# Attention on one core: three banks for transposed scores, and small transposes and projections moved into the ring of score slots

## The diff under test

Transposed scores take banks 4, 5 and 7 in turn. Mb, O, Y and PR no longer have a bank: each takes the next slot of the ring of S units, in the order of one list (`attn_plan`) that replaces `timeline` and the counters of bank 7. The S unit beside the T tiles now begins at tile e=1 of one key block and ends at tile e=0 of the next, and the PV comes after tile e=0, one block and a half behind the tiles. Where only one kind of attention runs (`c.og == 2`), O is transposed and normalised once for two quads; the output copies of two quads stand side by side in `osb`. `yb` is doubled, so that two batch rows alternate. Events move: in stages with cross attention Mb goes to tile 10, O to 6, N to 8, Y to 14, PR to 20 of a quad.

```diff
-        yb, yb2 = (arenaB[:, lo:lo + 2 * C].rearrange("p (k c) -> p k c", k=2) for lo in (5504, 5760))
-        yT = arenaB[:, 6016:6272]
+        yb = arenaB[:, 5504:6016].rearrange("p (r k c) -> p r k c", r=2, k=2)
+        yb2 = arenaB[:, 6016:6272].rearrange("p (k c) -> p k c", k=2)
+        yT = arenaB[:, 6272:6528]
...
+            c.og = 2 if c.ns == 1 else 1
...
+            def ring(*name):
+                c.place[name[0:3] if name[0] == "S" else name[0:2]] = len(c.place)
+                ev.append(name)
+
+            def turn_at(q, i):
+                g = q % QUADS
+                if i == c.ma_at and q + 1 < NQ4:
+                    ev.extend(("Ma", q + 1, k) for k in range(c.D_OPS))
+                if i == c.mb_at and q + 1 < NQ4:
+                    ring("Mb", q + 1)
+                if i == c.o_at and q and q % c.og == 0:
+                    ring("O", q - 1)
+                if i == c.n_at and q and c.ns == 2:
+                    ev.append(("N", q - 1))
+                if (g, i) == c.y_at and q >= QUADS:
+                    ring("Y", q // QUADS - 1)
+                if (g, i) == c.pr_at and q >= QUADS:
+                    ring("PR", q // QUADS - 1)
...
             if c.cross:
+                c.ma_at, c.mb_at, c.o_at, c.n_at, c.y_at, c.pr_at = 2, 10, 6, 8, (0, 14), (0, 20)
             else:
+                c.ma_at, c.mb_at, c.o_at, c.n_at, c.y_at, c.pr_at = 0, 2, 3, 3, (2, 1), (3, 1)
...
+            for q in range(NQ4):
+                for i in range(NT):
+                    u, e = i // 2, i % 2
+                    if e:
+                        units = range(u * NS // NG, (u + 1) * NS // NG) if q + 2 < NQ4 else range(0)
+                        beside = (q + 2, units[0]) if len(units) else None
+                        alone = units[1:]
+                        ev.append(("T", q, u, 1, beside))
+                    else:
+                        ev.append(("T", q, u, 0, beside))
+                        if beside:
+                            ring("S", beside[0], beside[1], False)
+                        for k in alone:
+                            ring("S", beside[0], k, True)
+                        beside, alone = None, []
+                        if i >= 4:
+                            ev.append(("PV", q, u - 2))
+                        elif q:
+                            ev.append(("PV", q - 1, NG - 2 + u))
+                            if u == 1:
+                                ev.append(("OE", q - 1))
+                    turn_at(q, i)
...
-        def misc_bank():
-            return psum[:, 7, :]
...
+        def t_bank(c, q, u, e):
+
+            return (4, 5, 7)[(q * c.NT + 2 * u + e) % 3]
...
+            def slot(*name):
+
+                at = c.place[name]
+                if at >= 2:
+                    pe.wait_ge(s.s_free, at - 1)
+                return 2 * (at % 2)
...
-                if hp == 0 and not (isinstance(b, int) and b == 0 and idx_c < 2):
-                    pe.wait_ge(s.p_ready, lin(b, QUADS * c.NT, idx_c - 1))
+                if hp == 0 and at >= 3:
+                    pe.wait_ge(s.p_ready, at - 2)
...
+            def t_unit(q, u, e, beside):
+
+                t_half(q, u, e, 0)
+                if beside:
+                    n = s_steps(beside[1])
+                    if e:
+                        s_begin(*beside)
+                    for step in range((n + 1) // 2):
+                        last = s_step(*beside, 1 - e, step)
+                t_half(q, u, e, 1)
+                if beside:
+                    for step in range((n + 1) // 2, n):
+                        last = s_step(*beside, 1 - e, step)
+                    if e == 0:
+                        last.then_inc(s.s_filled, 1)
...
+                elif kind == "O":
+                    bk = slot("O", q)
+                    pe.wait_ge(s.o_evac, q + 1)
+                    for k in range(4):
+                        src = k % 2 * 2 + k // 2 if c.og == 2 else k
+                        last = pe.transpose(psum[:, bk, k * P:(k + 1) * P], osb[:, src * P:(src + 1) * P], ident[:, :])
+                    last.then_inc(s.s_filled, 1)
...
+            def o_norm(q):
+
+                bank = psum[:, filled("O", q), :]
+                b, g = q // QUADS, q % QUADS
+                den = bank.rearrange("p (n c) -> p n c", c=VC)[:, :, D]
+                if q >= c.og:
+                    dve.wait_ge(s.s_free, c.place["O", q - c.og] + 1)
+                dve.reciprocal(rec[:, 0:16], den).then_inc(s.o_chain, 1)
+                dve.wait_ge(s.o_chain, 3 * q + 1 if c.ns == 2 else q // 2 + 1)
+                J = 4 * c.og
+                for a in range(c.ns):
+                    num = bank[:, 256 * a:256 * (a + c.og)].rearrange("p (q j c) -> p q j c", q=2, j=J)[:, :, :, 0:D]
+                    r = rec[:, 8 * a:8 * (a + c.og)].rearrange("p (q j) -> p q j", q=2).unsqueeze(3)\
+                        .to_broadcast([P, 2, J, D])
+                    at = 32 * (g - c.og + 1)
+                    dst = (yb[:, b % 2], yb2)[a][:, :, at:at + D * J].rearrange("p q (j d) -> p q j d", j=J)
+                    ins = dve.tensor_tensor(dst, num, r, ALU.mult)
+                    ins.then_inc(s.s_free if a == c.ns - 1 else s.o_chain, 1)
```

More of the change, by code:

```diff
@@ L597, in attn_cfg @@
             c.D_OPS = c.cross + 2 * c.self_
[L598 to L609, removed]
-            if c.cross:
[L611 to L619, removed]
-            else:
[L621 to L644, removed]
-            return ev
@@ L647, in build @@
[L647 to L671, removed]
-        def misc_bank():
-            return psum[:, 7, :]
+            c.og = 2 if c.ns == 1 else 1
+            c.place = {}
+            c.plan = attn_plan(c)
+        NQ4 = B * QUADS
+        def attn_plan(c):
+            NT, NS, NG = c.NT, c.NS, c.NG
+            ev = []
+            def ring(*name):
[15 more added lines that the diff above has]
+                    ring("PR", q // QUADS - 1)
+            if c.cross:
+                c.ma_at, c.mb_at, c.o_at, c.n_at, c.y_at, c.pr_at = 2, 10, 6, 8, (0, 14), (0, 20)
+            else:
+                c.ma_at, c.mb_at, c.o_at, c.n_at, c.y_at, c.pr_at = 0, 2, 3, 3, (2, 1), (3, 1)
+            for k in range(NS):
+                ring("S", 0, k, True)
+            ev.extend(("Ma", 0, k) for k in range(c.D_OPS))
+            for k in range(NS):
+                if k == min(4, NS - 1):
+                    ring("Mb", 0)
+                ring("S", 1, k, True)
+            beside, alone = None, []
[13 more added lines that the diff above has]
+                            ring("S", beside[0], k, True)
+                        beside, alone = None, []
+                        if i >= 4:
[5 more added lines that the diff above has]
+                    turn_at(q, i)
+            ev += [("PV", NQ4 - 1, NG - 2), ("PV", NQ4 - 1, NG - 1), ("OE", NQ4 - 1)]
+            ring("O", NQ4 - 1)
+            if c.ns == 2:
+                ev.append(("N", NQ4 - 1))
+            ring("Y", B - 1)
+            ring("PR", B - 1)
+            return ev
@@ L681, in seg, with s_begin, s_step @@
             return None, u, (P if u < KT - 1 else KLAST), T
+        def t_bank(c, q, u, e):
+            return (4, 5, 7)[(q * c.NT + 2 * u + e) % 3]
         def attn_pe(pe, c):
             s = c.at
-            def s_begin(b, g, k):
-                idx_c = g * c.NS + k
-                if k == 0:
[L690 to L696, removed]
+            def slot(*name):
[3 more added lines that the diff above has]
+                return 2 * (at % 2)
+            def s_begin(q, k):
+                if k == 0:
+                    pe.wait_ge(s.kq_loaded[q % QUADS], 16 * c.nkq * (q // QUADS + 1))
+                slot("S", q, k)
+            def s_step(q, k, e, step):
+                g = q % QUADS
+                bank = 2 * (c.place["S", q, k] % 2) + e
                 rows, half64 = slice(64 * e, 64 * e + ROWS), slice(64 * e, 64 * e + 64)
@@ L756, in t_half, with pv_unit @@
                     last.then_inc(s.t_filled, 1)
-            def pv_unit(b, g, u):
-                pe.wait_ge(s.p_ready, lin(b, QUADS * c.NT, g * c.NT + 2 * u + 2))
+            def t_unit(q, u, e, beside):
[12 more added lines that the diff above has]
+                        last.then_inc(s.s_filled, 1)
+            def pv_unit(q, u):
+                g = q % QUADS
+                pe.wait_ge(s.p_ready, q * c.NT + 2 * u + 2)
                 if u == 0:
[L762 to L765, removed]
+                    pe.wait_ge(s.v_copied, c.nv * (q + 1))
+                    if q:
+                        pe.wait_ge(s.o_evac, q)
+                pr = p_ring[:, (q * c.NG + u) % 4]
                 own, t, m, n = seg(c, u)
@@ L776, in pv_unit @@
                 last.then_inc(s.pv_done, 1)
[L778 to L812, removed]
-                        last.then_inc(s.misc_filled, 1)
-                    elif kind == "Y":
-                        i = misc_index(b, g, "Y")
```

(145 more changed lines are left out.)

189 lines of the change are left out of this document (57 added, 132 removed).

## What the kernel has to compute

```python
# layer 1: causal attention plus cross attention, one projection
att = where(causal, q @ k.T * scale, -inf)          # 256 x 256 per head
y = softmax(att) @ v
attc = qc @ kc.T * scale                            # 256 x 1601 per head
y = y + softmax(attc) @ vc
x = x + y.reshape(B, 256, 128) @ Wp + bp
# layer 2: gated experts (not touched)
# layer 3: cross attention alone
x = x + softmax(qh @ kh.T * scale) @ vh @ Wo + bo
# layer 4: causal attention alone with rotary positions, then capacity experts
x = x + softmax(where(causal, scores, -1e9)) @ v @ Wproj
...
```

## Where the time went without the edit

| what | value |
|---|---|
| median of 3 runs | 4681.9 us |
| profiled execution, its own time | 4682.73 us |
| span of the profile | 4680.6 us |
| TensorE (PE) busy | 4152.5 us, 89% |
| VectorE (DVE) busy | 3291.8 us, 70% |
| ScalarE (ACT) busy | 2838.9 us, 61% |
| exponentials, L863, ACT | 3840, 2057.8 us busy, 722.5 us idle before them |
| maxima of cross scores, L893, DVE | 2048, 1977.8 us busy, 287.6 us idle before them |

### Profiler output for the unedited kernel

How to read it: one execution, slowest core, us unless ns; L and a number is a source line. 1 busy time by engine, 2 the same in 40 slices (tenths; PEclk the granted TensorE clock), 3 DMA queues, 4 the chain that set the end, 5 groups by cost and what they waited for, 6 DMA issues and landing times. The chain is left out here.

```text
span 4680.6 us, 106718 instructions
## 1 busy us (share of the span) xinstructions
PE 4152.5 (89%) x42180; PEld 2300.5 (49%) x42180; DVE 3291.8 (70%) x5172; ACT 2838.9 (61%) x5320; POOL 328.0 (7%) x1217
## 2 busy tenths in 40 slices
PE   3769999999999979999956999999999948978999
PEld 1523333333433348888833333333333325657998
DVE  6568888888888845555555888888888695663322
ACT  3537777777777743333344677777777824443554
POOL 3000000000000000000000000000000001220000
PEclk8879999999999979999978999999999979987999
DMA  5853323333233210000059232332323132120000
GB/s 168 268 133 51 60 48 58 54 54 58 49 56 55 48 55 1 0 0 0 1 153 265 45 56 48 55 57 46 58 46 59 27 118 57 44 80 1 0 0 18
DMA packets 276095, 286.76 MB, mean 61 GB/s; under 512 B 31236, under 2 KB 216280, under 8 KB 274776
## 3 DMA queue, kind: packets, MB, share of 16 engines
q1 hardware_dynamic: 275672, 280.86, 26.7%
HBM read 172.05 MB, written 107.52 MB: 60 GB/s over the span
## 5 line engine op out<-in xcount | busy, mean ns | idle before, releaser
L863 ACT ACTIVATE arenaA<-psum 128x512 f32<-128x512 f32 (+2 forms) x3840 | 2057.8, 582 | 722.5 <-PE psum L753 502.5
L893 DVE TENSOR_REDUCE mp<-psum 128x2 f32<-128x802 f32 x2048 | 1977.8, 991 | 287.6 <-PE psum L700 250.0
L753 PE MATMUL psum<-arenaA,kst 51*128 51x256 bf16 (+1 forms) x6656 | 1212.4, 276 | 47.2 <-ACT arenaA L863 3.9
L700 PE MATMUL psum<-kst,arenaA 48*128 48x401 bf16 x4096 | 1132.9, 345 | 99.2 <-DVE mp L893 43.8
L774 PE MATMUL psum<-arenaA,arenaB 128*32 128x256 f32 x13312 | 1065.5, 391 | 12.4 <-ACT osb L873 12.0
L753 PEld LDWEIGHTS psum<-arenaA,kst 51*128 51x128 bf16 (+1 forms) x6656 | 406.7, 96 | 937.8 <-ACT arenaA L863 802.6
L1288 PEld LDWEIGHTS psum<-arenaA,arenaB 128*128 128x128 f32 x4096 | 536.4, 191 | 45.8 <-ACT arenaB L1347 1.6
L1288 PE MATMUL psum<-arenaA,arenaB 128*128 (+1 forms) x4096 | 540.2, 275 | 0.9 <-ACT arenaB L1347 0.8
L700 PEld LDWEIGHTS psum<-kst,arenaA 48*128 48x128 bf16 x4096 | 333.3, 93 | 225.2 <-DVE mp L893 141.0
L774 PEld LDWEIGHTS psum<-arenaA,arenaB 128*32 128x32 f32 x13312 | 265.7, 108 | 362.0 <-issue 334.3
L1342 ACT ACTIVATE arenaB<-psum,stat 128x512 f32<-128x512 f32 x256 | 176.4, 689 | 358.4 <-PE psum L1297 358.4
(11 more groups left out here) (169 smaller groups left out, 4178.4 us busy)
## 6 DMA issues: line engine op xcount, KB each, us to landing
kx_d<-arenaB SPq DMA_DIRECT2D x96, 400.2 KB
kst<-kx_d SPq DMA_DIRECT2D x256, 150.1 KB
kst<-kx_d SPq DMA_DIRECT2D x256, 100.1 KB
vx_d<-arenaB SPq DMA_DIRECT2D x32, 768.0 KB
arenaB<-vx_d SPq DMA_DIRECT2D x32, 768.0 KB
arenaB<-in_ctxT SPq DMA_DIRECT2D x32, 400.2 KB, 5.4
kst<-kx_d SPq DMA_DIRECT2D x256, 50.0 KB
qs_d<-arenaB SPq DMA_DIRECT2D x48, 256.0 KB, 3.4
```

The lines of the kernel that those rows point to most:

```text
L700: return pe.matmul(psum[:, bank, 0:SC], qst[rows, g, hp, qt * P:(qt + 1) * P], kst[rows, g, hp, k0:k0 + SC], start=True, stop=True)
L753: last = pe.matmul(ps[:, hp, :], kst[rows, g, hp, t * P:t * P + m], qst[rows, g, hp, :], start=True, stop=True)
L863: act.activation(p_ring[0:m, grp % 4, 2 * e:2 * e + 2, 0:n], psum[0:m, 4 + idx_c % 2, 0:2 * n].rearrange("p (j q) -> p j q", j=2), ACT.Exp ...
L893: dve.tensor_reduce(mp[:, g % 2, qt, hp:hp + 3:2, quarter], psum[:, bk:bk + 2, 0:SC], AX.X, ALU.max, negate=True)\
```

## Expected

With the third bank VectorE's maxima bind the cross-attention stages; cross stage 62 us less, mixed stage 99, causal 0 to 10, together about 160 us, ring-turn idle included. Predicted 4525 us, range 4430 to 4640.

## On the chip

Faster: a run takes 1.3% less time than it did.

The kernel after takes 4619.98 us (median of 4 runs, 4617.6 to 4622.37) against 4682.03 us: 62 us less, a ratio of 0.9866 with a 95% interval of 0.9849 to 0.9883. The profiled execution took 4622.37 us, its span is 4620.7 us.

A forecast was written before the change was run, and what follows sets the result against it.

The forecast's parts named there:

- A third bank removes the stops before the second tile: Cross-attention stages: three tiles stand ahead of ScalarE, bringing TensorE and ScalarE from 1.33 us or more to about 1.1 us a round.
- Each turn in the ring costs 0.3 us of idle VectorE, some two a quad: Ring of two score slots: each small turn empties the double buffer once, an estimated 0.3 us of VectorE idle.
- VectorE binds once the bank is there; 1.0 and 1.5 us of idle a quad: VectorE's maxima of 991 ns bind: cross stage 17 us a quad (about 1 idle), mixed stage 20.4 us (about 1.5).
- A quad takes 22 us: Stage with causal and cross attention before the change: about 22 us a quad, falling 1.6 us to 20.4, 99 us in all.
- Causal stage: 0 to 10 us less: Causal attention alone: bound by TensorE's many small matmuls (30.4 of 33 us), so 0 to 10 us less.
- Merged normalisation: Cross stage: one normalisation for two quads saves about 0.2 us of VectorE per quad.

## Afterwards

### Why the prediction was wrong

The forecast was 4525 us, 157 us less; measured were 62 us less. The direction was right, and so was the gain of the bank as a mechanism; the sum was more than twice the gain, mainly through the price of sharing the ring. Of its sum of 161 us (99 for the stage with both attentions, 62 for the cross stage, nothing for the causal one) 100 us are missing, 55, 22.5 and 22.5 in the three stages. By the kernels with two banks the ring cost 29, 23 and 28 us more there than the 0.6 us a quad, and nothing in the causal stage, that the forecast gave for its turns: that is most of it.

**Main cause of the outcome.** The third bank gains 197 us and the turns in the ring cost 152 us: two large effects of opposite sign. With the same order and the same shared ring, going from two banks for transposed scores to three takes the kernel from 4816.7 to 4620.0 us, 197 us less. Putting the small turns (transposed maxima, transposed outputs, projections) into the ring of two score slots, which is what frees that bank, costs 152 us: with two banks for transposed scores the kernel took 4664.6 us with the turns in a bank of their own and 4816.7 us with them in the ring. The new order and merged normalisation alone (two banks, turns in bank 7) account for the remaining 19 us less. -19 + 152 - 197 gives -64 us, and -62 were measured. By stage:

| stage | order and normalisation | turns into the ring | third bank | sum, as measured |
|---|---|---|---|---|
| both attentions | -20.2 | +66.3 | -90.5 | -44.4 |
| cross alone | +2.1 | +60.0 | -101.6 | -39.5 |
| causal alone | -3.6 | +27.7 | -1.6 | +22.5 |

The ring's price was measured at two banks; three banks and a bank for the turns don't fit into the eight, so its price at three was not measured by itself.

**"A third bank removes the stops before the second tile": right.** In the cross stage a round of two tiles, a product and the score unit beside them took 1.35 us (median of 327) and takes 1.07 us (median of 319) where no turn and no unpaired score unit stands in it. With the new order and two banks it takes 1.36 us, so the bank does it. Rounds with an unpaired score unit, three a quad, gain little: 1.53 us with two banks and 1.43 us with three.

**"Each turn in the ring costs 0.3 us of idle VectorE, some two a quad": the term that was mis-sized.** Against 0.6 us a quad the shared ring cost 1.04 us in the stage with both attentions, which has 2.5 turns a quad, and 0.94 us in the cross stage, which has two (66.3 and 60.0 us over 64 quads). The size for each turn alike was wrong as well: with two banks for transposed scores the round with the transposed maxima went from 1.43 to 2.33 us in both stages when the turns moved into the ring, 0.90 us, and the round with the outputs stayed at 1.65 us. So one turn of a quad has nearly the whole price. I counted what VectorE loses while the double buffer refills. I didn't count that TensorE, in order, can stop twice: for the slot of the turn and for the slot of the score unit behind it. The transposed maxima do both, as they come straight behind an unpaired score unit, so that three entries of a ring of two slots follow each other. In the kernel after they wait 0.63 us and the next score unit 0.60 us, and ScalarE stands 1.43 us. With that turn two tiles later its round fell from 2.18 to 1.80 us and the kernel took 24 us less, so crowding is a part of the price and not the whole.

**"VectorE binds once the bank is there; 1.0 and 1.5 us of idle a quad": wrong for the stage with both attentions, optimistic for the other.** I set VectorE's whole quad against a round of 1.1 us for TensorE and ScalarE, and left out what lengthens TensorE's quad: the three score units without a partner, causal tiles, transposes and projections. With VectorE's cross maxima cut to half the columns, TensorE and ScalarE still took 19.6 and 15.8 us a quad, while VectorE's full work is 18.4 and 16.0 us; the whole kernel fell by 211 us only. So in the stage with both attentions VectorE's work isn't the longest, and in the cross stage the two are level. VectorE and TensorE are tied by a ring of two slots that now has turns in it, and VectorE didn't run full: its idle time fell only from 3.2 to 2.6 us a quad with both attentions (87.5% busy of 21.0 us) and from 1.9 to 1.55 us in the cross stage (91.1% of 17.5).

**"A quad takes 22 us": misread.** That is the length of the window that was read, not the time of a quad. Over 48 quads of the stage with both attentions it was 21.6 us. The forecast end of 20.4 us missed the measured 21.0 by 0.6 us, and the saving was counted from 22, so it came out as 1.6 us a quad where 0.6 us was measured between quads inside the stage. The forecast for that stage was 99 us, and 44 us were measured from its start to its end.

**Not foreseen: the copy of the outputs waits behind exponentials.** Before the next quad's outputs can be accumulated, ScalarE has to copy out the last quad's, and with three banks it has more tiles queued ahead of that copy. From 600 to 1500 us TensorE waited for it 7.8 us before (41 times, at most 0.2 us) and 29.2 us after (43 times, up to 0.7 us), half a microsecond a quad more; with two banks and the shared ring it was 7.2 us in 38 waits (640 to 1500 us). That the bank causes it is read from the last two of these traces, which differ in the bank alone; what the copy costs in time was not tested by itself.

With two banks and the turns in bank 7 it was 7.6 us in 40 waits. The lines of it before and after:

```profile
PE psum L774 <- ACT osb L873: 7.8, 41, 0.2
```

```profile
PE psum L793 <- ACT osb L857: 29.2, 43, 0.7
```

**"Causal stage: 0 to 10 us less": wrong in sign, 22.5 us more.** The forecast gave this stage no price for the ring, as it took it to be bound by TensorE's many small matmuls (92% busy). A quad there has only two score units and two turns on average, so half the entries of the ring are now turns. The price of the sharing is 27.7 us by the two kernels with two banks (321.9 and 294.2 us); the third bank gives nothing (321.9 and 320.3). The waits of TensorE's matmuls show it (3830 to 4090 us after; waiting line and releaser, us, times, longest):

```profile
PE psum L709 <- DVE mps L877: 7.3, 38, 0.2
PE psum L709 <- DVE mrow L906: 5.0, 13, 0.4
```

L709 is the first matmul of a score unit. It now waits for VectorE to finish a unit or a copy of transposed maxima; of the kernel before, 3900 to 4150 us, the view shows no wait of a score unit. Part of the loss is not shown as idle time: 4616 matmuls take 280 us before (3890 to 4170 us), with TensorE busy 258.3 us, and 302 us after (3810 to 4112 us), with TensorE busy 273.55 us. So some 15 of the 22 us are shown as busy and 7 as idle. The timeline has a case that fits; how many there are wasn't counted. Before, the score unit (L705) starts beside its tile (L743), on the other rows:

```profile
4055.78 0.09 PEld L743 LDWEIGHTS psum<-arenaA,kss 48*128 48x128 bf16 x1 [0.17 <-issue]
...
4055.80 0.09 PEld L705 LDWEIGHTS psum<-kss,arenaA 48*128 48x128 bf16 x1
```

After, behind the transposed maxima (L813), the tile (L745) has run half alone before the unit (L709) may start:

```profile
4002.52 0.13 PEld L813 LDWEIGHTS psum<-ident,mpt_own 128*128 128x128 bf16 x2 [0.69 <-issue]
...
4002.75 0.09 PEld L745 LDWEIGHTS psum<-arenaA,kss 48*128 48x128 bf16 x1
...
4003.20 0.09 PEld L709 LDWEIGHTS psum<-kss,arenaA 48*128 48x128 bf16 x1 [0.23 <-DVE mrow L906]
```

**Merged normalisation: mis-sized on the low side.** Forecast 0.2 us a quad in the cross stage and nothing else. With normalisation for every quad the kernel took 4656.5 us, 36.5 us more, 17 us of it in the cross stage and 15 us in the causal stage, more than the some 10 us of VectorE's work it saves in each. In the cross stage it is TensorE's rounds that got fewer or shorter: one with outputs takes 1.65 us, of one quad or of two, so half as many save 0.2 us a quad, and the one with the transposed maxima takes 0.1 us less (2.18 and 2.28 us). The 17 us are 0.27 us a quad. In the causal stage the loss wasn't split.

The page "Perfetto Trace Analysis" of the Trainium skill, section "Optimization Strategy", says that a gap that repeats on the engine that should be full can mean that SBUF or PSUM has too little room for the next tile. The trace agrees: with two banks the second tile stood for its bank round by round (0.35 us in the rows of the kernel before), and a third bank took 197 us off the kernel whose turns are in the ring. Its section "Matmul Optimizations" asks that all eight banks be used. Both kernels use all eight, and the run with bank 7 left empty is the slowest of all, 4816.7 us; the rest of this case is about how eight are divided.

The page "PSUM — Partial Sum Buffer" of the Trainium skill, section "PSUM bank collisions raise a hardware error", says that two engines must not touch one bank in the same quadrant at once, whichever bytes they touch. By that rule the small turns can't take the half of the bank of outputs that is free in the cross stage while TensorE accumulates beside them. No run here shows it, and it wasn't tried.

### What to carry to other kernels

Before a buffer is taken from side work and that work is put into the ring of the main work, price both separately: the gain of the buffer, and for each side turn what the in-order producer can lose (a stop for the turn's slot, and one for the slot behind it), not only the consumer's refill. Don't price the turns alike. Here nearly the whole price was one turn, which stood behind a unit that nothing else hides, and the turn of the outputs, with as many transposes or more, cost nothing: so look at each place in the order before putting a turn there. Compare whole periods of every engine, odd units and side work included; where two come out nearly level, as here, don't count on either running full. And take the period from starts that are many quads apart, not from a window chosen to look like one.

### What the runs showed of the hardware

VectorE's maximum over PSUM went from 991 to 575 ns when its columns went from 802 to 400: 1.03 ns a column and, an estimate from the two, about 160 ns that don't depend on the length. So halving the columns didn't halve its time. TensorE's busy time was no measure of its work where matmuls on the two halves of its rows can overlap: 4616 matmuls of the causal stage showed as 258.3 or 273.55 us. A round with transposed outputs took 1.65 us with two transposes of 128 x 128 in it and with four, in the cross stage.
